# A graph kernel with the edges of both scatters laid out on 128 partitions in place of 125, and a last column of 20 rows

## The chip, the cores and the metric

The kernel runs on one core of a Trainium2 chip. The metric is the device time of one execution in microseconds, the median over several runs; less is better. Work is issued by five engines, each with its own instruction stream: TensorE (PE, with its weight load PEld), VectorE (DVE), ScalarE (ACT), GpSimd (POOL) and SyncE (SP, which here only starts transfers). Engines run side by side and wait for one another at semaphores. Gathers and scatters with computed row numbers ("indirect DMAs") are issued by POOL, one instruction for one index per partition, so at most 128 rows each.

## The reference

There are 12,500 nodes with 128 features and 212,500 directed edges `src -> dst` (100,000 drawn pairs in both directions and one loop per node, sorted by `dst`). Two layers follow one another, each with a residual and a layer norm:

```python
# layer 0: attention with two heads over the edges that end in a node
edge_attr = concat([cos((node_vec[src] - edge_weight) * time_w + time_b), edge_attr_64])
q, k, v = x @ Wq + bq, x @ Wk + bk, x @ Wv + bv
e = edge_attr @ We
alpha = sum(q[dst] * (k[src] + e), per head) / 8
a = softmax of alpha over the edges of one dst
x = layernorm(x + segment_sum((v[src] + e) * a, dst) + x @ Wskip + bskip)
# layer 1: two gated convolutions; here the sum runs over the edges that leave a node
for l in range(2):
    mask = sigmoid(concat([leaky(h[src] @ nb_w), leaky(h[dst] @ self_w)]) @ att_w + att_b)
    h = relu(segment_sum(mask * (h @ gcn_w)[dst], src) + gcn_b)
    total = total + h
out = layernorm(x + total)
```

## The kernel before

Nodes are held in 98 buckets of 128, one node per partition. For each of the two sums the edges are first sorted by bucket: every edge gets a row in a table in memory, so that 128 consecutive rows (a "tile") belong to one bucket and can be summed into it by a matmul with a one-hot matrix. There are at most 1760 tiles; four of them are a quad (`QUADS` = 440). The stages run one after the other, with a barrier between:

1. `node_tables`: q, k and v of all nodes; k and v go to a table in memory.
2. `bin_edges`: finds each edge's row for both sums and scatters the first table's records. The edges lie in SBUF as 125 partitions by 1700 columns. A *step* handles `STREAMS` = 5 columns, so there are 340 steps. A first loop counts edges per bucket (DVE makes one-hots, `one_hot`; PE adds them up in `ps_cnt`). A second loop, `rank`, finds the places: per step DVE makes two one-hots, PE ranks them with a triangular matrix (`before`, `rest`), DVE reads off the places and computes row numbers (`slot`, and a row number for the second table that stays in `late`). SP meanwhile loads the step's edge attributes and ACT copies the small fields into the record (`recs`, 68 words). POOL then issues five indirect scatters, one per column, of 125 records of 272 bytes into `rec0`. `slot` and `recs` have four buffers each; DVE, ACT and SP wait until the scatters of four steps ago have landed (`scattered`).
3. `attention`: goes over the 440 quads. SP loads the records of two quads at a time into `rec` (two buffers); POOL gathers their k and v rows (`a_g<-kvtab`, four gathers of 128 rows per quad, four buffers); DVE, PE and ACT do the attention. The second table's records are scattered here, between the gathers: `late` is taken four columns at a time by ACT (`take`, into `out_rec`, four buffers), and POOL issues four indirect scatters of 125 records of 8 bytes into `rec1` (`LATE` = 425 times four columns). POOL's program is in order and written out by hand: eight gathers for two quads, then two times four scatters.
4. `node_stage`, then twice `convolution` (POOL gathers `c_g<-ltab`, 128 rows per instruction) and `node_stage`.

`P` is 128, `EP` 125 and `EC` 1700. What the names of the trace carry ahead of a name (`b_`, `a_`, `c_`, `s_`) is the stage: binning, attention, convolution, node stage.

Of the kernel before, what the change touches and what calls it, by code (L numbers as in the profile page):

```python
# [22 lines left out]
P = 128  # L23
# [8 lines left out]
EP, EC = 125, E // 125  # L32
STREAMS = 5
STEPS = EC // STREAMS
# [12 lines left out]
SB = 7  # L47
# [8 lines left out]
assert EP * EC == E and STEPS * STREAMS == EC and NSTEP * SB == NB and STEPS % 4 == 0  # L56
# [62 lines left out]
def build(nc, a, out):  # L119
    top = ExitStack()  # L120
    with top:
# [23 lines left out]
        with ExitStack() as both:  # L145
            late = sb("late", [EP, EC, 3], I32, both)
# [167 lines left out]
def bin_edges(nc, st, a, c, late, rec0, btab):  # L314
# [11 lines left out]
    keys = two(sb, "keys", [EP, EC], I32)  # L326
    times = sb("times", [EP, EC])
    tmp = sb("tmp", [EP, EC], I32)
    bucket = two(sb, "bucket", [EP, EC], BF16)
    place = sb("place", [EP, EC])  # L330
    iota_b = sb("iota_b", [EP, NB], BF16)
    before = sb("before", [EP, EP], BF16)
    rest = sb("rest", [EP, EP], BF16)
    ones_b = sb("ones_b", [EP, EP], BF16)
    hot = [two(sb, f"hot{k}_", [EP, STREAMS, NB], BF16) for k in range(2)]
    cnt = two(sb, "cnt", [EP, STREAMS, NB])
    start = two(sb, "start", [EP, STREAMS, NB])
    bins = two(sb, "bins", [EP, 4, NB])
    tiles_i = sb("tiles_i", [EP, NB], I32)
# [7 lines left out]
    hit = two(sb, "hit", [EP, STREAMS, NB])  # L347
    posf = sb("posf", [EP, 2, STREAMS])
    pos = sb("pos", [EP, 2, STREAMS], I32)
    at_place = sb("at_place", [EP, 2, STREAMS], I32)  # L350
    at_tile = sb("at_tile", [EP, 2, STREAMS], I32)
    at_group = sb("at_group", [EP, STREAMS], I32)
    in_group = sb("in_group", [EP, STREAMS], I32)
    slot = [sb(f"slot{k}", [EP, STREAMS], I32) for k in range(4)]
    recs = [sb(f"recs{k}", [EP, STREAMS, R0]) for k in range(4)]
# [3 lines left out]

    edges_in, prep, prep_done, fill_done = sem("edges_in"), sem("prep"), sem("prep_done"), sem("fill_done")  # L360
# [15 lines left out]
    @block.sync  # L376
    def _(sp):
        sp.dma_start(keys[0][:], a["dst"].rearrange("(p c) -> p c", p=EP)).then_inc(edges_in, 16)
        sp.dma_start(keys[1][:], a["src"].rearrange("(p c) -> p c", p=EP)).then_inc(edges_in, 16)
        sp.dma_start(times[:], a["edge_weight"].rearrange("(p c) -> p c", p=EP)).then_inc(edges_in, 16)  # L380
        msgs = a["edge_attr_64"].rearrange("(p c) d -> p c d", p=EP)

        def turn(i):
            for u in range(4):
                wait_used(sp, scattered[u], 16 * STREAMS * i)
                sp.dma_start(recs[u][:, :, 4:R0], msgs[:, bass.ds((4 * i + u) * STREAMS, STREAMS), :]).then_inc(message_in[u], 16)

        turns(sp, 1, quarter, turn)
        sp.wait_ge(table_ready, 2)
        for k in range(2):  # L390
            sp.dma_start(btab[k].rearrange("(p c) -> p c", p=TP), bt_i[k][:]).then_inc(table_stored, 16)
        sp.wait_ge(table_stored, 32)

    @block.gpsimd
    def _(pool):
# [5 lines left out]
        with pool.Fori(0, quarter) as i:  # L401
            for u in range(4):
# [4 lines left out]
                for j in range(STREAMS):  # L407
                    nc.gpsimd.indirect_dma_start(  # L408
                        out=rec0, out_offset=bass.IndirectOffsetOnAxis(slot[u][:, j:j + 1].bitcast(U32), 0),
                        in_=recs[u][:, j, :], in_offset=None).then_inc(scattered[u], 16)  # L410
        for u in range(4):
            pool.wait_ge(scattered[u], 16 * STREAMS * quarter)

    @block.scalar
    def _(act):
        act.wait_ge(edges_in, 48)
        act.wait_ge(prep_done, 1)

        def turn(i):
            for u in range(4):  # L420
                wait_used(act, scattered[u], 16 * STREAMS * i)
                q = 4 * i + u
                nc.scalar.copy(recs[u][:, :, 0], cols(times, q))
                nc.scalar.copy(recs[u][:].bitcast(I32)[:, :, 1], cols(keys[1], q))
                nc.scalar.copy(recs[u][:, :, 2], cols(place, q)).then_inc(payload_ready, 1)

        turns(act, 1, quarter, turn)

    @block.tensor
    def _(pe):  # L430
        pe.wait_ge(prep_done, 1)

        for k in range(2):
            nc.tensor.matmul(ps_cnt[k][0:EP, 0:BINS], ones_b[:], flat(hot[k][1]), start=True, stop=True).then_inc(hot_used[k], 1)
        with pe.Fori(0, quarter) as i:
            for u in range(4):
                for k in range(2):
                    pe.wait_ge(hot_ready[k], 4 * i + (u + 1))
                    nc.tensor.matmul(ps_cnt[k][0:EP, 0:BINS], ones_b[:], flat(hot[k][u % 2]),
                                     start=False, stop=True, skip_group_check=True).then_inc(hot_used[k], 1)  # L440
        pe.wait_ge(start_ready, 1)
        for k in range(2):
            nc.tensor.matmul(ps_pos[k][0:EP, 0:BINS], c["ones"][0:1, 0:EP], start[k][0:1, :, :].rearrange("p s b -> p (s b)"), start=True, stop=True)
        with pe.Fori(0, quarter) as i:
            for u in range(4):

                for k in range(2):
                    pe.wait_ge(rank_hot_ready[k], 4 * i + (u + 1))
                    nc.tensor.matmul(ps_pos[k][0:EP, 0:BINS], before[:], flat(hot[k][u % 2]), start=False, stop=True,  # L449
                                     skip_group_check=True).then_inc(rank_ready[k], 1)  # L450

                for k in range(2):
                    pe.wait_ge(rank_read[k], 4 * i + (u + 1))
                    nc.tensor.matmul(ps_pos[k][0:EP, 0:BINS], rest[:], flat(hot[k][u % 2]), start=False, stop=True, skip_group_check=True)

    @block.vector
    def _(dve):
        dve.wait_ge(edges_in, 48)
# [7 lines left out]
        nc.vector.tensor_copy(iota_b[:], c["iota"][0:EP, 0:NB])  # L466
        nc.vector.tensor_scalar(before[:], c["iota"][0:EP, 0:EP], c["icol"][0:EP, 0:1], None, ALU.is_gt)
        nc.vector.tensor_scalar(rest[:], c["iota"][0:EP, 0:EP], c["icol"][0:EP, 0:1], None, ALU.is_le)
# [5 lines left out]
        def one_hot(k, u, q):  # L474
            return nc.vector.tensor_tensor(  # L475
                hot[k][u % 2][:], cols(bucket[k], q).unsqueeze(2).broadcast_to([EP, STREAMS, NB]),
                iota_b[:].unsqueeze(1).broadcast_to([EP, STREAMS, NB]), ALU.is_equal)

        def count(i):
            for u in range(4):  # L480
                for k in range(2):
                    wait_used(dve, hot_used[k], 4 * i + u)
                    one_hot(k, u, 4 * i + u).then_inc(hot_ready[k], 1)

        turns(dve, 1, quarter, count)
# [20 lines left out]
        def rank(i):  # L506
            for u in range(4):
                q = 4 * i + u
                cs = Chain(dve, pos_step, 28 * i + 7 * u)
                for k in range(2):  # L510
                    one_hot(k, u, q).then_inc(rank_hot_ready[k], 1)
                for k in range(2):
                    dve.wait_ge(rank_hot_ready[k], q + 1)
                    dve.wait_ge(rank_ready[k], q + 1)
                    nc.vector.tensor_tensor(flat(hit[k]), flat(hot[k][u % 2]), ps_pos[k][0:EP, 0:BINS], ALU.mult).then_inc(rank_read[k], 1)
                for k in range(2):
                    dve.wait_ge(rank_read[k], q + 1)
                    m = nc.vector.tensor_reduce(posf[:, k, :], hit[k][:], AX.X, ALU.add)
                    if k == 0:
                        m.then_inc(pos_step, 1)  # L520
                        cs.n += 1
                cs.then(m)
                cs.then(nc.vector.tensor_copy(pos[:], posf[:]))
                nc.vector.tensor_scalar(at_place[:], pos[:], P - 1, None, ALU.bitwise_and).then_inc(pos_step, 1)
                cs.n += 1
                cs.then(nc.vector.tensor_scalar(at_tile[:], pos[:], 7, None, ALU.logical_shift_right))

                nc.vector.scalar_tensor_tensor(cols(late, q)[:, :, 2], at_place[:, 1, :], float(MAX_TILES), at_tile[:, 1, :], ALU.mult, ALU.add)
                nc.vector.scalar_tensor_tensor(in_group[:], at_place[:, 0, :], float(GROUP), at_tile[:, 0, :], ALU.mult, ALU.add).then_inc(pos_step, 1)  # L530
                cs.n += 1
                cs.then(nc.vector.tensor_scalar(at_group[:], at_tile[:, 0, :], 3, None, ALU.logical_shift_right))
                wait_used(dve, scattered[u], 16 * STREAMS * i)
                nc.vector.scalar_tensor_tensor(slot[u][:], at_group[:], float(P * GROUP - GROUP), in_group[:],
                                               ALU.mult, ALU.add).then_inc(slot_ready, 1)
                assert cs.n == 7

        turns(dve, 1, quarter, rank)
# [9 lines left out]
def attention(nc, st, a, c, q_all, acc, kvtab, rec0, btab, late, rec1):  # L548
# [10 lines left out]
    LATE = EC // 4  # L559
# [806 lines left out]
```

## Time and profile before

| | us |
|---|---|
| median of 3 runs (13895.1 to 13897.95) | 13897.31 |
| span of the profiled execution | 16161.3 |
| `bin_edges`: loads and preparation, 320 to 353 | 33 |
| `bin_edges`: counting and start, 353 to 766 | 413 |
| `bin_edges`: ranks and scatters, 766 to 3328 | 2562 |
| `attention` while the second table is scattered, 3328 to 9516 | 6188 |
| `attention` after that, 9516 to 9715 | 199 |
| node stages and both convolutions, 9715 to 16161 | 6446 |

The profiled execution is 2264 us, or 16%, longer than the median of the runs; the trace does not tell in which stage a run without the profiler is shorter. Times of stages and instructions below are the profiled execution's. A "releaser" in a row is inferred from the number of the semaphore that was waited for. Stages use the same numbers again, so that in the attention a wait can be put down to a DMA of the binning stage: there `a_hotT <- DMA b_recs<-in_edge_attr` is ACT waiting for PE's transposes (`hot_turned`).

### The profile page before, as it was taken

How to read it: one execution, taken by the hardware profiler on the slowest of the kernel's cores; microseconds unless marked ns; L12 is line 12 of the kernel's file. 1: busy time of each engine (PE TensorE's matmuls, PEld its weight loads, DVE VectorE, ACT ScalarE, POOL GpSimd, SP SyncE). 2: the span in 40 equal slices, each digit the busy share in tenths (PEclk: the TensorE clock that was granted, in tenths of full speed). 3: DMA queues.
4: the chain of work that ended last, by engine and by line, in shares of the span. 5: the costliest groups of instructions: out<-in, count | busy, mean ns of one | idle time of the engine just before them, and what ended most of it. 6: DMA issues, size and time to landing. Idle time of an engine off the chain costs nothing. (4 is left out here: it accounts for less than half of the span.)

```text
span 16161.3 us, 179370 instructions
## 1 busy us (share of the span) xinstructions
PE 7528.3 (47%) x32950; PEld 6029.8 (37%) x32951; DVE 9695.1 (60%) x33227; ACT 3320.5 (21%) x9601; POOL 9239.5 (57%) x8701
## 2 busy tenths in 40 slices
PE   4933333346666666666566664333333343333331
PEld 3200000035555555555555564322222242222221
DVE  2966666656666666666666675555555555555556
ACT  0000000024444444444444440011111100000000
POOL 0077777766656666666666640366666606666663
PEclk8555555566666666766767675555555565555555
DMA  5022222222222222222222230112111311121113
GB/s 213 4 45 45 44 45 45 45 49 47 47 47 45 46 46 46 47 47 46 45 47 46 47 48 28 36 43 44 43 43 43 43 28 43 43 44 43 43 43 40
DMA packets 879818, 760.91 MB, mean 47 GB/s; under 512 B 661170, under 2 KB 714894, under 8 KB 879408
## 3 DMA queue, kind: packets, MB, share of 16 engines
q0 software_dynamic: 333120, 527.87, 16.4%
q1 hardware_dynamic: 518304, 169.68, 4.3%
q10 hardware_dynamic: 28368, 63.08, 1.0%
q8 instruction: 8, 0.13, 0.0%
q14 instruction: 18, 0.15, 0.0%
HBM read 601.47 MB, written 154.83 MB: 47 GB/s over the span
## 5 line engine op out<-in xcount | busy, mean ns | idle before, releaser
L1249 POOL DMA_INDIRECT c_g<-ltab,c_rec x3520 | 3352.3, 952 | 2902.3 <-issue 1105.2
L1283 PE MATMUL c_psA<-c_g,c_hot 128*128 128x128 f32 x7040 | 1821.9, 440 | 3602.8 <-DVE c_hot L1328 1976.8
L1283 PEld LDWEIGHTS c_psA<-c_g,c_hot 128*128 128x128 f32 x7040 | 1567.1, 328 | 3857.6 <-DVE acc L1325 2874.4
L667 POOL DMA_INDIRECT a_g<-kvtab,a_rec x1760 | 1747.9, 993 | 1974.3 <-DMA a_rec<-rec 1400.6
L408 POOL DMA_INDIRECT rec<-b_recs,b_slot x1700 | 2043.3, 1202 | 963.8 <-issue 958.4
L675 POOL DMA_INDIRECT rec<-a_out_rec x1700 | 2077.3, 1222 | 531.4 <-issue 517.0
L1303 DVE SCALAR_TENSOR_TENSOR c_junk<-iota,c_rec,regA 128x128 f32<-128x128 f32 x3520 | 1058.2, 349 | 1258.3 <-issue 910.0
L1325 DVE TENSOR_TENSOR acc<-acc,c_psA 128x128 f32 x3520 | 996.2, 283 | 1081.0 <-issue 913.4
L1328 DVE TENSOR_SCALAR c_hot<-iota,c_rec,c_gate 128x128 f32<-128x128 f32 x3520 | 1247.6, 357 | 0.0
L1257 ACT COPY c_rec<-c_records 128x8 f32 (+1 forms) x880 | 173.2, 197 | 4905.5 <-DVE c_hot L1328 2652.2
L449 PE MATMUL b_ps_pos<-b_hot,b_before 125*125 125x490 bf16 x680 | 423.9, 668 | 1600.7 <-DVE b_hot L475 1531.1
L785 PE MATMUL a_psT<-ident,a_rec 128*96 128x128 f32 x1760 | 404.6, 373 | 1547.3 <-ACT a_hotT L715 989.5
L726 ACT ACTIVATE a_sc<-a_miss,a_score 128x128 f32<-128x128 f32 x3520 | 1075.4, 389 | 18.6 <-DVE a_score L883 13.3
L943 DVE SCALAR_TENSOR_TENSOR acc<-acc,a_ex,a_psA 128x65 f32 x3520 | 837.7, 281 | 185.9 <-issue 138.6
L873 DVE TENSOR_TENSOR a_kk<-a_psE,a_g 128x512 f32<-128x512 f32 x440 | 301.5, 685 | 1029.4 <-DMA b_recs<-in_edge_attr 1023.8
L785 PEld LDWEIGHTS a_psT<-ident,a_rec 128*96 128x96 f32 x1760 | 240.5, 164 | 1688.3 <-ACT a_hotT L715 1079.2
L715 ACT COPY a_hotT<-a_psT 128x512 f32<-128x512 f32 x440 | 258.0, 586 | 2848.4 <-DMA b_recs<-in_edge_attr 1906.5
L475 DVE TENSOR_TENSOR b_hot<-b_bucket,b_iota_b 125x490 bf16<-125x490 bf16 x1360 | 821.1, 667 | 29.7 <-issue 29.4
L449 PEld LDWEIGHTS b_ps_pos<-b_hot,b_before 125*125 125x125 bf16 x680 | 122.2, 180 | 1903.1 <-DVE b_hot L475 1825.2
L793 PE MATMUL a_psE<-a_we,a_eaT 96*128 96x128 f32 x3520 | 803.8, 400 | 18.9 <-DVE a_vv L876 9.1
L812 PEld LDWEIGHTS a_psM<-a_mx,a_hotT 128*128 128x128 f32 x3520 | 669.4, 283 | 323.0 <-DVE a_mx L900 300.9
L803 PE MATMUL a_psQ<-regA,a_hotT 128*128 x3520 | 788.9, 401 | 0.0
(176 smaller groups left out, 15164.8 us busy)
## 6 DMA issues: line engine op xcount, KB each, us to landing
rec<-n_fill ACTq DMA_DIRECT2D x4, 14960.0 KB
a_rec<-rec SPq DMA_DIRECT2D x220, 272.0 KB
c_g<-ltab,c_rec POOLq DMA_INDIRECT x3520
b_recs<-in_edge_attr SPq DMA_DIRECT2D x340, 156.2 KB
a_g<-kvtab,a_rec POOLq DMA_INDIRECT x1760
rec<-b_recs,b_slot POOLq DMA_INDIRECT x1700
rec<-a_out_rec POOLq DMA_INDIRECT x1700
ltab<-s_trow SPq DMA_DIRECT2D x28, 451.5 KB
```

The costliest lines, as they stand in the source:

```text
L408: nc.gpsimd.indirect_dma_start(out=rec0, out_offset=bass.IndirectOffsetOnAxis(slot[u][:, j:j + 1].bitcast(U32), 0), in_=recs[u][:, j, :], ...
L475: return nc.vector.tensor_tensor(hot[k][u % 2][:], cols(bucket[k], q).unsqueeze(2).broadcast_to([EP, STREAMS, NB]), iota_b[:].unsqueeze(1) ...
L667: nc.gpsimd.indirect_dma_start(out=g[r][:, j, :], out_offset=None, in_=kvtab, in_offset=bass.IndirectOffsetOnAxis(idx, 0)).then_inc(gather ...
L675: nc.gpsimd.indirect_dma_start(out=rec1, out_offset=bass.IndirectOffsetOnAxis(out_rec[r][:, j, 2:3].bitcast(U32), 0), in_=out_rec[r][:, j, ...
L726: m = nc.scalar.activation(sc[:, j, h, :], miss[r % 2][:, j, :], ACT.Identity, bias=score[r % 2][:, j, h:h + 1], scale=1.0)
L793: m = nc.tensor.matmul(psE[:, j * D:(j + 1) * D], eaT[r % 2][:, j * P:(j + 1) * P], we[:], start=True, stop=True)
L943: nc.vector.scalar_tensor_tensor(at, at, ex[r % 2][:, 1, j, h:h + 1], sums(j)[:, h * HW:(h + 1) * HW], ALU.mult, ALU.add).then_inc(added, 1)
L1249: nc.gpsimd.indirect_dma_start(out=g[r][:, j, :], out_offset=None, in_=ltab, in_offset=bass.IndirectOffsetOnAxis(rec[r][:, j, 0:1].bitcast ...
L1283: m = nc.tensor.matmul(psA[r][:, j * D:(j + 1) * D], hot[r % 2][:, j, :], g[r][:, j, 0:D], start=True, stop=True)
L1303: m = nc.vector.scalar_tensor_tensor(junk[:, 4 * (r % 2) + j, :], c["iota"][:], rec[r][:, j, 1:2], s1, ALU.is_equal, ALU.mult, accum_out=z ...
L1325: nc.vector.tensor_tensor(at, at, psA[(r - 3) % 4][:, j * D:(j + 1) * D], ALU.add).then_inc(added, 1)
L1328: m = nc.vector.tensor_scalar(hot[p % 2][:, j, :], c["iota"][:], rec[p][:, j, 1:2], gate[p % 2][:, j:j + 1], ALU.is_equal, ALU.mult)
```

## The change

Edges are laid out on 128 partitions by 1660 columns, and the 20 edges that are left over stand in the first 20 partitions of one more column. `EC` becomes 1660, `STEPS` 333 in place of 340, and `LATE` 416 in place of 425. The other four columns of the last step, and the partitions from 20 on of its first, hold a key that belongs to no bucket; they are counted nowhere and not scattered. The loops over steps run 83 times four steps, and the last step is written out behind each loop on DVE, PE, ACT and POOL. In all there are 1661 scatters in each of the two stages where there were 1700: 1660 of 128 rows and one of 20.

```diff
-EP, EC = 125, E // 125
+EC = E // P
+LEFT = E - P * EC
 STREAMS = 5
-STEPS = EC // STREAMS
+STEPS = EC // STREAMS + 1
+COLS = STEPS * STREAMS
+NO_BUCKET = 127
...
-    keys = two(sb, "keys", [EP, EC], I32)
+    keys = two(sb, "keys", [P, COLS], I32)
...
-    recs = [sb(f"recs{k}", [EP, STREAMS, R0]) for k in range(4)]
+    recs = [sb(f"recs{k}", [P, STREAMS, R0]) for k in range(4)]
...
-        sp.dma_start(keys[0][:], a["dst"].rearrange("(p c) -> p c", p=EP)).then_inc(edges_in, 16)
-        sp.dma_start(keys[1][:], a["src"].rearrange("(p c) -> p c", p=EP)).then_inc(edges_in, 16)
-        sp.dma_start(times[:], a["edge_weight"].rearrange("(p c) -> p c", p=EP)).then_inc(edges_in, 16)
-        msgs = a["edge_attr_64"].rearrange("(p c) d -> p c d", p=EP)
+        sp.wait_ge(ends_set, 3)
+        for to, name in ((keys[0], "dst"), (keys[1], "src"), (times, "edge_weight")):
+            sp.dma_start(to[:, 0:EC], a[name][0:P * EC].rearrange("(p c) -> p c", p=P)).then_inc(edges_in, 16)
+            sp.dma_start(to[0:LEFT, EC:EC + 1], a[name][P * EC:E].rearrange("(p c) -> p c", p=LEFT)).then_inc(edges_in, 16)
+        msgs = a["edge_attr_64"][0:P * EC, :].rearrange("(p c) d -> p c d", p=P)
...
         turns(sp, 1, quarter, turn)
+        sp.wait_ge(scattered[0], 16 * STREAMS * quarter)
+        sp.dma_start(recs[0][0:LEFT, 0, 4:R0], a["edge_attr_64"][P * EC:E, :]).then_inc(message_in[0], 16)
...
+        pool.wait_ge(slot_ready, STEPS)
+        pool.wait_ge(payload_ready, STEPS)
+        pool.wait_ge(message_in[0], 16 * quarter + 16)
+        nc.gpsimd.indirect_dma_start(
+            out=rec0, out_offset=bass.IndirectOffsetOnAxis(slot[0][0:LEFT, 0:1].bitcast(U32), 0),
+            in_=recs[0][0:LEFT, 0, :], in_offset=None).then_inc(scattered[0], 16)
...
+        for t in keys:
+            nc.vector.memset(t[:, EC:COLS], NO_BUCKET * P).then_inc(ends_set, 1)
+        nc.vector.memset(times[:, EC:COLS], 0.0).then_inc(ends_set, 1)
...
-    LATE = EC // 4
+    LATE = EC // 4 + 1
...
-    out_rec = [sb(f"out_rec{k}", [EP, 4, 3], I32) for k in range(4)]
+    out_rec = [sb(f"out_rec{k}", [P, 4, 3], I32) for k in range(4)]
...
-            for j in range(4):
+            n, m = (1, LEFT) if not is_loop(q) and q == LATE - 1 else (4, P)
+            for j in range(n):
                 nc.gpsimd.indirect_dma_start(
-                    out=rec1, out_offset=bass.IndirectOffsetOnAxis(out_rec[r][:, j, 2:3].bitcast(U32), 0),
-                    in_=out_rec[r][:, j, 0:2].bitcast(F32), in_offset=None).then_inc(scattered[r], 16)
+                    out=rec1, out_offset=bass.IndirectOffsetOnAxis(out_rec[r][0:m, j, 2:3].bitcast(U32), 0),
+                    in_=out_rec[r][0:m, j, 0:2].bitcast(F32), in_offset=None).then_inc(scattered[r], 16)
```

On SP's queue, at the start of `bin_edges`, this stood (a row is line, operation, target and source, shape):

```order
L378 DMA b_keys<-in_dst 125x1700
L379 DMA b_keys<-in_src 125x1700
L380 DMA b_times<-in_edge_weight 125x1700
L386 DMA b_recs<-in_edge_attr 125x5x64 x4
```

and now stands:

```order
L384 DMA b_keys<-in_dst 128x1660
L385 DMA b_keys<-in_dst 20x1
L384 DMA b_keys<-in_src 128x1660
L385 DMA b_keys<-in_src 20x1
L384 DMA b_times<-in_edge_weight 128x1660
L385 DMA b_times<-in_edge_weight 20x1
L391 DMA b_recs<-in_edge_attr 128x5x64 x4
```

Each of the three loads has a second one of 20 words behind it, and the edge attributes of the first steps stand behind six loads in place of three.

On POOL, the scatter loop of `bin_edges` up to its end was this (a row's last number is how many such instructions follow one another):

```order
L403 REGISTER_ALU
L408 DMA rec<-b_recs,b_slot 225280x68 x5
L401 REGISTER_ALU
L401 COMPARE_AND_BRANCH
L147 UNCONDITIONAL_BRANCH
```

and is now this:

```order
L410 REGISTER_ALU
L415 DMA rec<-b_recs,b_slot 225280x68 x5
L408 REGISTER_ALU
L408 COMPARE_AND_BRANCH
L421 DMA rec<-b_recs,b_slot 225280x68
L150 UNCONDITIONAL_BRANCH
```

The loop keeps its five scatters per step; the one scatter of 20 rows stands behind it.

On POOL in `attention`, behind the loop that holds gathers and scatters, this stood:

```order
L686 REGISTER_ALU
L686 COMPARE_AND_BRANCH
L675 DMA rec<-a_out_rec 225280x2 x12
L693 UNCONDITIONAL_BRANCH
L693 ISA
L663 ISA
L667 DMA a_g<-kvtab,a_rec 128x257 x4
```

and now stands:

```order
L724 REGISTER_ALU
L724 COMPARE_AND_BRANCH
L713 DMA rec<-a_out_rec 225280x2 x5
L731 UNCONDITIONAL_BRANCH
L731 ISA
L700 ISA
L704 DMA a_g<-kvtab,a_rec 128x257 x4
```

The loop with scatters runs 103 times where it ran 105 times, the rest behind it is five scatters in place of twelve, and the loop of gathers alone runs two times more.

## Rows read from the trace of the kernel before

**Rows 1.** The page: span, and both scatters' groups among the costliest.
```profile
span 16161.3 us, 179370 instructions
...
L408 POOL DMA_INDIRECT rec<-b_recs,b_slot x1700 | 2043.3, 1202 | 963.8 <-issue 958.4
L675 POOL DMA_INDIRECT rec<-a_out_rec x1700 | 2077.3, 1222 | 531.4 <-issue 517.0
```
**Rows 2.** Busy time in windows: ranks and scatters, attention with and without scatters.
```profile
766.00:3328.00 2562.00, 845.26 (x1356) 243.27 (x1356) 1582.63 (x4412) 137.41 (x1008) 2043.32 (x1700) 0.50 0.22 44
3328.00:9516.00 6188.00, 3803.06 (x20308) 3486.62 (x20308) 3854.40 (x11826) 2563.80 (x6349) 3763.51 (x3397) 0.69 0.22 46
9516.00:9715.00 199.00, 130.50 (x812) 120.58 (x812) 154.57 (x499) 98.36 (x234) 62.70 (x66) 0.74 0.44 65
```
**Rows 3.** The timeline over one step of `rank`: start us, length us, engine.
```profile
1506.23 1.19 POOL L408 DMA_INDIRECT rec<-b_recs,b_slot  x1 [0.30 <-issue]
...
1506.40 1.25 DVE L475 TENSOR_TENSOR b_hot<-b_bucket,b_iota_b 125x490 bf16<-125x490 bf16 x2
...
1511.08 0.16 DVE L532 TENSOR_SCALAR b_at_group<-b_at_tile 125x5 int32<-125x5 int32 x1
...
1513.70 1.19 POOL L408 DMA_INDIRECT rec<-b_recs,b_slot  x1 [0.30 <-issue]
1513.73 0.17 DVE L534 SCALAR_TENSOR_TENSOR b_slot<-b_at_group,b_in_group 125x5 int32<-125x5 int32 x1 [2.49 <-DMA rec<-b_recs,b_slot]
```
**Rows 4.** Tile views: ns of one indirect DMA, min/median/max; one scatter, both gathers.
```profile
L408 POOL DMA_INDIRECT rec<-b_recs,b_slot x1700: 1183/1190/2057, 766.6 to 3326.3; - x189
...
L667 POOL DMA_INDIRECT a_g<-kvtab,a_rec x1760: 941/949/2430, 3342.2 to 9657.4; - x196
...
L1249 POOL DMA_INDIRECT c_g<-ltab,c_rec x3520: 939/947/1073, 10266.5 to 15979.5; - x196
```
**Rows 5.** The DMA view of 1500 to 1600 us, in `rank`: packets by size, queue, scatters.
```profile
DMA packets 11967, 4.57 MB, mean 46 GB/s; under 512 B 11303, under 2 KB 11303, under 8 KB 11967
...
q0 software_dynamic: 3192, 2.34, 12.9%
...
rec<-b_recs,b_slot POOLq DMA_INDIRECT x67
```
**Rows 6.** The same view of 11000 to 11500 us, in a convolution with gathers alone.
```profile
DMA packets 10564, 21.83 MB, mean 44 GB/s; under 512 B 5280, under 2 KB 5280, under 8 KB 10564
...
c_g<-ltab,c_rec POOLq DMA_INDIRECT x330
```
**Rows 7.** The timeline over two quads of the attention with scatters: POOL, and ACT's wait.
```profile
6029.57 1.32 POOL L667 DMA_INDIRECT a_g<-kvtab,a_rec  x1 [7.01 <-DMA a_rec<-rec]
...
6039.15 0.94 POOL L667 DMA_INDIRECT a_g<-kvtab,a_rec  x1 [0.30 <-issue]
6040.40 1.22 POOL L675 DMA_INDIRECT rec<-a_out_rec  x1 [0.30 <-issue]
...
6050.99 1.18 POOL L675 DMA_INDIRECT rec<-a_out_rec  x1 [0.30 <-issue]
...
6053.14 0.59 ACT L715 COPY a_hotT<-a_psT 128x512 f32<-128x512 f32 x1 [11.53 <-DMA b_recs<-in_edge_attr]
...
6059.22 1.17 POOL L667 DMA_INDIRECT a_g<-kvtab,a_rec  x1 [7.04 <-DMA a_rec<-rec]
```
**Rows 8.** POOL's timeline in the attention behind the last scatter, six quads apart.
```profile
9568.00 1.20 POOL L667 DMA_INDIRECT a_g<-kvtab,a_rec  x1 [8.86 <-DMA a_rec<-rec]
...
9628.39 1.04 POOL L667 DMA_INDIRECT a_g<-kvtab,a_rec  x1 [10.41 <-issue]
```
**Rows 9.** The timeline at the start of `bin_edges`: first load issued, first use.
```profile
320.01 0.30 SPq L378 DMA_DIRECT2D b_keys<-in_dst  x1
...
341.70 1.29 DVE L460 COPY late<-b_keys 125x1700 int32<-125x1700 int32 x1 [28.08 <-DMA b_times<-in_edge_weight]
```
**Rows 10.** Groups of 353 to 747 us: the counting loop's one-hots.
```profile
L475 DVE TENSOR_TENSOR b_hot<-b_bucket,b_iota_b 125x490 bf16<-125x490 bf16 x680 | 393.9, 665 | 0.1
```

More of the change, by code:

```diff
@@ L145, in build @@
         with ExitStack() as both:
-            late = sb("late", [EP, EC, 3], I32, both)
+            late = sb("late", [P, COLS, 3], I32, both)
             with ExitStack() as st:
@@ L324, in two @@
         return [f(f"{name}{k}", *more) for k in range(2)]
-    keys = two(sb, "keys", [EP, EC], I32)
[L327 to L339, printed above, removed]
+    keys = two(sb, "keys", [P, COLS], I32)
+    times = sb("times", [P, COLS])
+    tmp = sb("tmp", [P, COLS], I32)
+    bucket = two(sb, "bucket", [P, COLS], BF16)
+    place = sb("place", [P, COLS])
+    iota_b = sb("iota_b", [P, NB], BF16)
+    before = sb("before", [P, P], BF16)
+    rest = sb("rest", [P, P], BF16)
+    ones_b = sb("ones_b", [P, P], BF16)
+    hot = [two(sb, f"hot{k}_", [P, STREAMS, NB], BF16) for k in range(2)]
+    cnt = two(sb, "cnt", [P, STREAMS, NB])
+    start = two(sb, "start", [P, STREAMS, NB])
+    bins = two(sb, "bins", [P, 4, NB])
+    tiles_i = sb("tiles_i", [P, NB], I32)
     TP = 111
@@ L346, in bin_edges @@
     bt_i = two(sb, "bt_i", [TP, tcols], I32)
[L347 to L354, printed above, removed]
-    recs = [sb(f"recs{k}", [EP, STREAMS, R0]) for k in range(4)]
+    hit = two(sb, "hit", [P, STREAMS, NB])
+    posf = sb("posf", [P, 2, STREAMS])
+    pos = sb("pos", [P, 2, STREAMS], I32)
+    at_place = sb("at_place", [P, 2, STREAMS], I32)
+    at_tile = sb("at_tile", [P, 2, STREAMS], I32)
+    at_group = sb("at_group", [P, STREAMS], I32)
+    in_group = sb("in_group", [P, STREAMS], I32)
+    slot = [sb(f"slot{k}", [P, STREAMS], I32) for k in range(4)]
+    recs = [sb(f"recs{k}", [P, STREAMS, R0]) for k in range(4)]
     ps_cnt = [st.enter_context(nc.psum_tensor(f"b_ps_cnt{k}", [P, 512], F32)) for k in range(2)]
@@ new lines, in rank @@
+        def rank(i, u):
+            for k in range(2):
+                pe.wait_ge(rank_hot_ready[k], 4 * i + (u + 1))
+                nc.tensor.matmul(ps_pos[k][0:P, 0:BINS], before[:], flat(hot[k][u % 2]), start=False, stop=True,
+                                 skip_group_check=True).then_inc(rank_ready[k], 1)
+            for k in range(2):
+                pe.wait_ge(rank_read[k], 4 * i + (u + 1))
+                nc.tensor.matmul(ps_pos[k][0:P, 0:BINS], rest[:], flat(hot[k][u % 2]), start=False, stop=True, skip_group_check=True)
@@ L444, in _ @@
         with pe.Fori(0, quarter) as i:
             for u in range(4):
[L447 to L454, printed above, removed]
+                rank(i, u)
@@ L540, in _, with rank_four @@
+        def rank_four(i):
+            for u in range(4):
+                rank(i, u)
+        turns(dve, 1, quarter, rank_four)
+        rank(quarter, 0)
         for k in range(2):
@@ L757, in _ @@
         first = (LATE - 5) // 4
-        assert 4 * first + 5 == LATE
         body(0, 0, 1, None)
@@ L763, in _ @@
                 body(4 * i + (2 + r), (2 + r) % 4, 2 * i + (2 + r // 2) if r % 2 == 0 else None, i + (5 + r) // 4)
-        with act.Fori(first, (QUADS - 2) // 4) as i:
+        for q in range(4 * first + 2, 4 * first + 6):
+            body(q, q % 4, q // 2 + 1 if q % 2 == 0 else None, (q + 3) // 4 if q + 3 < LATE else None)
+        with act.Fori(first + 1, (QUADS - 2) // 4) as i:
             for r in range(4):
```

124 lines of the change are left out of this document (67 added, 57 removed).

## The prediction

> **What bounds the kernel now.** I read the page first. Two of its costliest groups are the two scatters that the change touches: 1700 indirect DMAs each, 1202 and 1222 ns of POOL's time in the mean, and behind most of them idle time that is put down to "issue", which means that POOL waited for nothing [rows 1]. Then the windows, stage by stage: in the scatter stage of `bin_edges` POOL is busy 2043 of 2562 us, DVE 1583 and PE 845; in the attention nobody is busy for more than 63% of the time [rows 2]. So the two stages need to be read apart.
>
> In the scatter stage the timeline shows POOL issuing one scatter after the other, 1.19 us each and 0.30 us between them, 7.47 us for the five of a step. DVE's work for a step runs from the one-hots at 1506.40 to 1511.24; with the 0.17 us of the slot numbers that is 5.0 us, and then it idles 2.49 us until the scatter of four steps ago has landed and its buffer is free [rows 3]. PE and ACT are shorter still. POOL's issue is the bound, by 2.5 us a step; the whole stage is 2562 us for 1700 scatters, 1.507 us each, of which 1.49 are the regular case and 0.017 hiccups.
>
> In the attention POOL's two quads are a cycle of 29.65 us: eight gathers (6029.57 to 6040.1), eight scatters (6040.40 to 6052.2), then 7.04 us of waiting for the records of the next quads [rows 7]. That wait could mean that the scatters cost nothing. They do cost: behind the last scatter, with the same work on all other engines, six quads take 60.4 us, 20.1 us for two, and POOL then waits 9 to 10 us in place of 7 [rows 8]. With scatters it is 29.1 us in the mean (6188 us over 425 quads [rows 2]). The reason stands in the same rows: ACT waits 11.53 us for PE's transposes and gets on at 6053.14, 1.0 us behind the last scatter's end; the reload of the records comes behind that, and POOL's next gather 6 us later [rows 7]. So PE gives nothing on while POOL scatters. I can't see why, only that the end of the scatters releases the cycle.
>
> **The price of a scatter of 128 rows.** This decides nearly everything, and the trace has no such scatter. The nearest rows from both sides: the scatter of 125 rows takes 1.190 us in the median, scaled by its rows (128/125) 1.219; the gathers of 128 rows on the same queue take 0.949 and 0.947, though their rows are 1028 and 516 bytes long [rows 4]. Bytes are thus not the price. The packets tell which row is nearer. In a convolution 330 gathers make 10564 packets, 32 each, and half of them, 16, are of 2 to 8 KB: 128 rows in sixteen equal parts [rows 6]. In the scatter stage 67 scatters make 3192 packets, 48 each, though they move half the bytes; only 664 of all packets there are of 2 to 8 KB, ten for each scatter, and so some 38 are small [rows 5]. I take 0.947 us for 128 rows, and keep 1.219 as the other end.
>
> The Trainium skill has the rule ("DMA: Bandwidth & Descriptors", the section on why a DMA increments its semaphore by 16): a transfer runs on the largest number up to 16 of DMA engines that divides its outer dimension, so on 5 for 125 rows and on 16 for 128. By that rule, the trace agrees: ten packets of 25 half-rows on five. The same section speaks against the change in an exception: some direct copies issued by POOL are spread over all sixteen with a rounded-up share for each, and if that held here, 125 rows would already be as well spread as 128, and the time would be that of the rival "no shorter" below; ten large packets in place of sixteen [rows 5] speak against it.
>
> **The sum**, against the span of 16161 us.
> - Scatter stage: 1660 scatters of 0.947 + 0.30 + 0.017 = 1.264 us are 2098 us, and the one of 20 rows at most 1.3, so 2100 in place of 2562: -462. Of this 59 are the 39 scatters fewer (39 x 1.507) and 403 the shorter ones. Cover: a step of POOL becomes 6.3 us, DVE's 5.0 stay below it. The step behind the loop waits for nothing new: its buffer is free four steps early, some 25 us. Bounds: 1.219 in place of 0.947 makes 2550, -12.
> - Attention, scatters shorter: the same 0.243 us on eight scatters is 1.94 us per two quads; 1660 / 8 = 207.5 such turns: -403. Bounds: nothing, if POOL's wait of 7.04 us grows by the same amount; or all of the 9.0 us by which a turn with scatters is longer (29.1 - 20.1). I take the first-named since the cycle runs through the end of the scatters.
> - Attention, nine quads without scatters: 9 x 9.0 / 2 = -40.
> - Counting: 680 one-hots take 393.9 us [rows 10], 1.159 us per step; seven steps: -8.
> - Loads: the three arrays are there 21.7 us after the first issue [rows 9]. Three small loads more cost an issue each (0.30, so +1); an even split may save up to two thirds of the way (5 of 16 parts in place of one, -14). I take -6.
> - Three memsets of five columns, the last step's code behind the loops, two runs more of POOL's loop of gathers: +2 in all. The extra load of 20 rows on SP waits for a scatter that landed long before, and only the bucket table stands behind it, which is needed after the stage.
>
> Sum: -462 - 403 - 40 - 8 - 6 + 2 = -917, span 15244. The median of the runs before is 13897, 2264 less than the span, and no row tells which stage is shorter without the profiler. If all shrink alike, -917 is -789 (13108); if POOL's issue keeps its time, 12980. I predict 13030.
>
> **Rivals.**
> - *PE's standstill goes too* (14%). It comes with scatters of 125 rows and not with gathers of 128; if the small packets cause it, a turn falls from 29.1 to about 21 (POOL's own 16 issues are then 8 x 1.25 + 8 x 1.26 = 20.1, as long as the other engines' 20.1). For: [rows 8]. Against: the binning stage has the same scatters, and there DVE and PE run on without a gap beyond their buffers. 207.5 x 8.1 in place of 403 makes -2195 in all: 11700 to 12010.
> - *The attention hides it* (12%): POOL's wait takes the 1.94 us. For: it does wait. Against: the turn without scatters. -514: 13380 to 13455.
> - *No shorter* (15%): the price doesn't hang on the split. At 1.190 us only the counts gain: -59 - 40 - 8 - 6 = -113, 13784 to 13800 (10%); at 1.219 by rows -12 in the scatter stage, and in the attention 8 x 0.03 x 207.5 = +50 against -40, so no change (5%). Against: gathers of twice the row length at one price, and the packets.
> - *Slower* (3%): filling sixteen queues costs more than filling five. The scatter stage is longer than now from 1.507 x 1700 / 1660 - 0.317 = 1.226 us per scatter on. As a price, the gathers' spread from median to longest (1.073 / 0.947 = 1.13 [rows 4]) on 1.190 makes 1.35: 205 us more in the scatter stage and 8 x 0.16 x 207.5 - 40 = 226 in the attention, about 14290. Gathers already fill sixteen, at 0.947.
>
> My forecast has 56%. Two profiled numbers carry it (0.243 us, 1661 times in each of two stages), and both stages have a floor near by: DVE's 5.0 us per step, and 20.1 us per turn.
>
> **Range and chances.** From 12250, which takes in part of the first rival, to 13800, the dear end of the third. About 0.2% (28 us) is what a measurement can tell from no change. Faster by more: my forecast, the first two rivals and most of the third, 0.91; the same 0.05; slower 0.04.
>
> **What would show it.** Median of the scatters near 0.95 us, and 32 packets for each in place of 48; POOL's window of the scatter stage at 2100 us, with DVE's wait for the slot down from 2.5 to about 1.2 us; a turn of two quads at 27.5 us. Medians at 1.19 or more make the prediction wrong at its first step; a turn at 29 or at 21 us makes the attention's term wrong. The scatter stage at some 1700 us would mean that DVE had become its bound.

## The result, and the profile after

The changed kernel takes 13094.5 us (median of 4 runs, 13089.29 to 13099.47) where the kernel before takes 13896.2 (4 runs, 13893.69 to 13897.95): a ratio of 0.9425, with a 95% interval of 0.9414 to 0.9435. That is 802 us less; the prediction had 867 less, 13030. The profiled execution of the changed kernel has a span of 13087.5 us, so unlike the one before it is as long as a run.

On the page of the changed kernel both scatters are shorter in the mean than in [rows 1], but neither is at the 0.95 us that was forecast:

```profile
span 13087.5 us, 178806 instructions
...
L415 POOL DMA_INDIRECT rec<-b_recs,b_slot x1660 | 1705.3, 1027 | 931.1 <-issue 919.5
...
L713 POOL DMA_INDIRECT rec<-a_out_rec x1661 | 1661.3, 1000 | 506.4 <-issue 440.2
```

Its tile views (ns, min/median/max) tell why. The medians are near the 0.947 of the prediction, 0.958 and 0.959 us in place of the 1.190 of [rows 4]; the means of 1.027 and 1.000 come from a tail. The last row is the single scatter of 20 rows:

```profile
L713 POOL DMA_INDIRECT rec<-a_out_rec x1661: 879/959/1517, 2997.6 to 7278.2; - x185
L415 POOL DMA_INDIRECT rec<-b_recs,b_slot x1660: 954/958/2445, 746.1 to 2956.3; - x185
L421 POOL DMA_INDIRECT rec<-b_recs,b_slot x1: 879/879/879, 2957.5 to 2957.5; - x1
```

Its windows answer to [rows 2]; the last one is the node stages and convolutions, which the change doesn't touch:

```profile
746.00:2959.00 2213.00, 775.99 (x1328) 138.22 (x1327) 1529.76 (x4321) 134.58 (x987) 1706.18 (x1661) 0.50 0.19 50
2959.00:7280.00 4321.00, 3230.04 (x19880) 2986.89 (x19881) 3687.03 (x11587) 2521.13 (x6217) 3290.81 (x3326) 0.76 0.26 65
7280.00:7560.00 280.00, 191.90 (x1243) 177.47 (x1241) 228.05 (x739) 150.49 (x358) 95.00 (x98) 0.78 0.42 77
7560.00:13087.00 5527.00, 2238.10 (x9098) 1948.82 (x9098) 3532.53 (x15688) 502.41 (x1969) 3342.57 (x3521) 0.52 0.23 47
```

That last stretch took 6446 us in the profiled execution of before and 5527 here, with the same code. The execution of before was thus slow by itself. A second profile of that kernel (the first experiment) is what the stages are compared with below.

The timeline over one step of the scatter stage answers to [rows 3]: four scatters of a step are regular, and the first takes 1.39 us.

```profile
1504.97 0.96 POOL L415 DMA_INDIRECT rec<-b_recs,b_slot  x1 [0.30 <-issue]
1505.99 0.17 DVE L566 SCALAR_TENSOR_TENSOR b_slot<-b_at_group,b_in_group 128x5 int32<-128x5 int32 x1 [1.86 <-DMA rec<-b_recs,b_slot]
...
1506.12 1.25 DVE L504 TENSOR_TENSOR b_hot<-b_bucket,b_iota_b 128x490 bf16<-128x490 bf16 x2
...
1506.23 1.39 POOL L415 DMA_INDIRECT rec<-b_recs,b_slot  x1 [0.30 <-issue]
...
1507.54 1.25 DVE L547 TENSOR_TENSOR b_hit<-b_hot,b_ps_pos 128x490 f32<-128x490 bf16 x2 [0.17 <-PE b_ps_pos L470]
...
1507.93 0.95 POOL L415 DMA_INDIRECT rec<-b_recs,b_slot  x1 [0.30 <-issue]
...
1512.97 1.39 POOL L415 DMA_INDIRECT rec<-b_recs,b_slot  x1 [0.30 <-issue]
```

From 1506.23 to 1512.97 a step is 6.74 us, not 6.3. DVE begins the two one-hots 0.11 us ahead of the scatter (in [rows 3] it began them 0.17 behind it), and the scatter ends at 1507.62, 0.25 us behind the pair. The first one-hot of the pair by itself, from the timeline of 1506.13 to 1506.2:

```profile
1506.12 0.67 DVE L504 TENSOR_TENSOR b_hot<-b_bucket,b_iota_b 128x490 bf16<-128x490 bf16 x1
```

It ends at 1506.79 and the scatter 0.83 us behind that, though the second one-hot runs to 1507.37. The products (`b_hit`) at 1507.54 are as long as the one-hots, but read one of their inputs from PSUM; the scatter that begins within them takes 0.95.

In the DMA view of 1500 to 1600 us, which answers to [rows 5], 76 scatters now make 2397 packets, 32 each in place of 48:

```profile
q0 software_dynamic: 2397, 2.61, 8.1%
...
rec<-b_recs,b_slot POOLq DMA_INDIRECT x76, 2.2
```

POOL's timeline in the attention (against [rows 7]) shows the next turn of two quads beginning 20.83 us later, and POOL waits for nothing in it. Of [rows 7]'s wait of 7 us for the records nothing is left.

```profile
5014.76 0.98 POOL L704 DMA_INDIRECT a_g<-kvtab,a_rec  x1 [0.30 <-issue]
5016.04 1.39 POOL L704 DMA_INDIRECT a_g<-kvtab,a_rec  x1 [0.30 <-issue]
...
5025.23 1.00 POOL L713 DMA_INDIRECT rec<-a_out_rec  x1 [0.30 <-issue]
...
5034.32 0.96 POOL L713 DMA_INDIRECT rec<-a_out_rec  x1 [0.30 <-issue]
5035.59 0.98 POOL L704 DMA_INDIRECT a_g<-kvtab,a_rec  x1 [0.31 <-issue]
```

At the start of `bin_edges` the loads have landed 8.9 us after the first issue ([rows 9]: 21.7):

```profile
320.77 0.36 SPq L384 DMA_DIRECT2D b_keys<-in_dst  x1
...
329.71 1.29 DVE L489 COPY late<-b_keys 128x1665 int32<-128x1665 int32 x1 [8.97 <-DMA b_times<-in_edge_weight]
```

### The profile page after: what moved, and what is told of

The parts are those of the page before. It is cut to its first block and busy times, and to the rows that moved or that the text cites. A ratio compares the mean times of both kernels' runs of the same rounds, so it can differ in the third digit from the quotient of the medians.

```text
span 13087.5 us, 178806 instructions
## 1 busy us (share of the span) xinstructions
PE 6940.2 (53%) x32908; PEld 5429.3 (41%) x32909; DVE 9447.8 (72%) x33125; ACT 3327.0 (25%) x9571; POOL 8451.4 (65%) x8623
## 3 DMA queue, kind: packets, MB, share of 16 engines
q0 software_dynamic: 303424, 524.13, 17.7%
## 5 line engine op out<-in xcount | busy, mean ns | idle before, releaser
L415 POOL DMA_INDIRECT rec<-b_recs,b_slot x1660 | 1705.3, 1027 | 931.1 <-issue 919.5
L713 POOL DMA_INDIRECT rec<-a_out_rec x1661 | 1661.3, 1000 | 506.4 <-issue 440.2
L470 PE MATMUL b_ps_pos<-b_hot,b_before 128*128 128x490 bf16 x666 | 388.6, 589 | 1321.7 <-DVE b_hot L504 1321.7
L868 PE MATMUL a_psA<-a_wv,a_hot 128*128 128x130 f32 x3520 | 597.9, 322 | 667.3 <-DVE a_wv L968 666.3
L504 DVE TENSOR_TENSOR b_hot<-b_bucket,b_iota_b 128x490 bf16<-128x490 bf16 x1332 | 801.7, 663 | 29.4 <-issue 29.0
L868 PEld LDWEIGHTS a_psA<-a_wv,a_hot 128*128 128x128 f32 x3520 | 521.4, 226 | 723.8 <-DVE a_wv L968 723.8
L851 PE MATMUL a_psM<-a_mx,a_hotT 128*128 128x2 f32 x3520 | 601.2, 293 | 372.9 <-DVE a_mx L939 371.8
L851 PEld LDWEIGHTS a_psM<-a_mx,a_hotT 128*128 128x128 f32 x3520 | 565.8, 244 | 508.3 <-DVE a_mx L939 506.3
L832 PE MATMUL a_psE<-a_we,a_eaT 96*128 96x128 f32 x3520 | 679.4, 353 | 0.0
L842 PE MATMUL a_psQ<-regA,a_hotT 128*128 x3520 | 649.1, 346 | 0.4 <-issue 0.4
```

What stands on the lines that cost most here:

```text
L415: nc.gpsimd.indirect_dma_start(out=rec0, out_offset=bass.IndirectOffsetOnAxis(slot[u][:, j:j + 1].bitcast(U32), 0), in_=recs[u][:, j, :], ...
L713: nc.gpsimd.indirect_dma_start(out=rec1, out_offset=bass.IndirectOffsetOnAxis(out_rec[r][0:m, j, 2:3].bitcast(U32), 0), in_=out_rec[r][0:m ...
L851: m = nc.tensor.matmul(psM[:, 2 * j:2 * j + 2], hotT[p][:, j * P:(j + 1) * P], mx[p % 2][:, j + 1, :], start=True, stop=True)
L868: m = nc.tensor.matmul(sums(j), hot[p][:, j, :], wv[p % 2][:, j, :, :].rearrange("p h w -> p (h w)"), start=True, stop=True)
```

## The experiments

Unless another kernel is named, the edits are on the changed kernel.

**The kernel before, profiled again.** No edit.

> The kernel before, profiled once more. Theory 1: the long turns of the attention (29.1 us for two quads, PE giving nothing on while POOL scatters) and the 16% by which the profiled execution was longer than the other runs belong to that one execution. Then this span is near 13895 us, the node stages and convolutions take 5527 us as in the changed kernel (they took 6446), the scatter stage stays at about 2560, and a turn of two quads is POOL's own 16 issues, 8 x 1.25 + 8 x 1.49 = 21.9 us and up to 1 us of hiccups, about 22.9. Theory 2: they belong to the kernel with 125 rows, and the change has ended them. Then a turn is again some 29 us, the attention with scatters some 6000 us, and the span over 15000.

The span is 13884.1 us. Its windows:

```profile
766.00:3323.00 2557.00, 846.30 (x1356) 244.92 (x1355) 1580.45 (x4412) 137.39 (x1008) 2038.46 (x1700) 0.50 0.22 44
3323.00:8157.00 4834.00, 3369.89 (x20308) 3138.79 (x20308) 3813.51 (x11826) 2580.23 (x6351) 3785.61 (x3396) 0.75 0.27 60
8157.00:8357.00 200.00, 130.64 (x812) 121.29 (x812) 154.75 (x499) 97.05 (x232) 62.57 (x67) 0.72 0.46 73
8357.00:13884.00 5527.00, 2235.57 (x9098) 1946.48 (x9098) 3537.70 (x15688) 502.54 (x1969) 3342.75 (x3521) 0.52 0.21 47
```

One turn of its attention on POOL, up to the start of the next:

```profile
5028.14 1.37 POOL L667 DMA_INDIRECT a_g<-kvtab,a_rec  x1 [0.30 <-issue]
...
5039.06 1.22 POOL L675 DMA_INDIRECT rec<-a_out_rec  x1 [0.30 <-issue]
...
5051.27 1.38 POOL L667 DMA_INDIRECT a_g<-kvtab,a_rec  x1 [0.30 <-issue]
```

This turn is 23.1 us, sixteen issues one behind the other; the mean is 22.7 (4834 us over 425 quads). Theory 1 holds: the turns of 29 us, and PE's standstill in them, belong to that one execution, and the other runs of this kernel lie between 13882 and 13898 us. The scatter stage is the same in both profiles (2557 and 2562). This gives the ledger of the change by stages, in us:

| | before | after | difference | forecast |
|---|---|---|---|---|
| up to the first scatter | 766 | 746 | -20 | -14 |
| scatter stage | 2557 | 2213 | -344 | -462 |
| attention | 4834 + 200 | 4321 + 280 | -433 | -443 |
| the rest | 5527 | 5527 | 0 | 0 |
| sum | 13884 | 13087 | -797 | -917 (with +2 of extras) |

**125 rows in the scatter stage alone.**

```diff
-                        out=rec0, out_offset=bass.IndirectOffsetOnAxis(slot[u][:, j:j + 1].bitcast(U32), 0),
-                        in_=recs[u][:, j, :], in_offset=None).then_inc(scattered[u], 16)
+                        out=rec0, out_offset=bass.IndirectOffsetOnAxis(slot[u][0:125, j:j + 1].bitcast(U32), 0),
+                        in_=recs[u][0:125, j, :], in_offset=None).then_inc(scattered[u], 16)
```

> The changed kernel with 125 rows in each of the 1660 scatters of the scatter stage (the records of partitions 125 to 127 are left out, so the output misses those edges); the attention's scatters keep 128. Theory 1, the price hangs on the rows per DMA engine (125 rows: five engines with 25 each; 128: sixteen with 8): the scatter's median goes from 0.958 back to 1.190 us and its packets from 32 to 48, a step from 6.74 to 7.47 us, the stage from 2213 to about 2500 and the kernel from 13094 to about 13380. Theory 2, the price goes by the rows in all: 125 rows cost 0.936, and the kernel stays at 13094 or comes below it.

It takes 13384.4 us, ratio to the kernel before 0.9637 (0.9622 to 0.9652). The tile view and the DMA view of 1500 to 1600 us:

```profile
L415 POOL DMA_INDIRECT rec<-b_recs,b_slot x1660: 1182/1187/2059, 746.1 to 3242.3; - x185
```
```profile
q0 software_dynamic: 3206, 2.34, 12.8%
...
rec<-b_recs,b_slot POOLq DMA_INDIRECT x67, 2.9
```

Three rows fewer make each scatter 0.229 us dearer, with 48 packets again. The stage is 2499 us (746 to 3245): 286 of the 344 us are the shorter scatter, and 58 are left for the 39 scatters that are no more (59 forecast).

**125 rows in the attention alone.** `(4, P)` becomes `(4, 125)` in `scatter`.

> The changed kernel with 125 rows in each of the 1660 scatters of the attention (the second table misses the records of partitions 125 to 127); the scatter stage keeps 128. Theory 1, POOL's issue is the attention's bound: each scatter is 0.23 us longer, a turn of two quads goes from 20.8 to about 22.7 us, the attention with scatters from 4321 to about 4710, the kernel from 13094 to about 13480. Theory 2, the prediction's rival that the small packets make PE stand still: a turn of 29 us, the kernel near 14800. Theory 3, the attention hides its scatters: turn and time unchanged, 13094.

It takes 13483.0 us, ratio 0.9707 (0.9692 to 0.9722); the median of the scatter is 1.181, and the attention takes 4721 + 276 us, 396 more than in the changed kernel. The time is 3 us from theory 1's 13480; PE's standstill didn't come back with the 125 rows, and nothing hid them. Of the 433 us in the ledger 37 are left for the nine quads without scatters (40 forecast). That agreement is luck: the forecast took 9.0 us a turn from the slow execution, and in the second profile five turns behind the last scatter take 97.9 us, 19.6 each beside 22.7 with scatters.

```profile
8188.83 0.94 POOL L667 DMA_INDIRECT a_g<-kvtab,a_rec  x1 [9.71 <-issue]
...
8286.75 1.06 POOL L667 DMA_INDIRECT a_g<-kvtab,a_rec  x1 [10.27 <-DMA a_rec<-rec]
```

At that price nine quads are 14 us. Where the other 23 come from isn't shown; the same attention code takes 4601, 4612 and 4592 us in the changed kernel, the run with 125 rows in the scatter stage and the run further down with DVE's wait one instruction earlier, so some ten of them can be differences between runs.

**Other numbers of rows.** The edits are the same two places, with 120 and 124, and with 64 and 126.

> The changed kernel with 120 rows in each of the 1660 scatters of the scatter stage and 124 in each of the attention (the records of the partitions above are left out). Divided evenly over the largest number of engines up to 16, 120 rows are fifteen times 8, 124 are four times 31. Theory 1, the price goes by the rows per engine, from 0.958 us at 8 and 1.187 at 25 that is 13.5 ns for each: 120 rows cost 0.958 as 128 do, 124 rows 0.958 + 23 x 0.0135 = 1.27; the scatter stage stays at 2213, the attention with scatters grows from 4321 by 0.31 x 1660 to about 4830, the kernel is near 13600. Theory 2, a number of rows that doesn't go into sixteen equal parts costs a flat 0.23 us more: both cost 1.19, and the kernel is near 13770. Theory 3, the price goes by all rows: both are at or below 0.958, and the kernel at or below 13094.

> The changed kernel with 64 rows in each of the 1660 scatters of the scatter stage and 126 in each of the attention (the records of the partitions above are left out). 64 rows are sixteen times 4, 126 are fourteen times 9. Theory 1, 13.5 ns for each row of one engine: 64 rows cost 0.90, 126 rows 0.972; the scatter stage is near 2120, the attention with scatters near 4345, the kernel near 13030. Theory 2, a flat 0.23 us more for what doesn't go into sixteen equal parts: 126 rows cost 1.19 and the kernel is near 13480, with 64 rows at 0.958. Theory 3, by all rows, from 128 at 0.958 and the rest of an issue fixed at the 0.85 that 13.5 ns per row leave: 64 rows near 0.90, 126 rows just below 0.958.

The two take 13705.8 and 13030.7 us, one run each; theory 1 had 13600 and 13030. Medians of the tile views in us, with the split that the rule cited in the prediction gives (a record has 272 bytes in the scatter stage and 8 in the attention):

| rows | engines x rows | scatter stage | attention | expected by theory 1 |
|---|---|---|---|---|
| 64 | 16 x 4 | 0.892 | | 0.90 |
| 128 | 16 x 8 | 0.958 | 0.959 | |
| 126 | 14 x 9 | | 0.978 | 0.972 |
| 120 | 15 x 8 | 0.993 | | 0.958 |
| 125 | 5 x 25 | 1.187 | 1.181 | |
| 124 | 4 x 31 | | 1.317 | 1.27 |

**DVE's wait one instruction earlier.** This tests where the tail of the scatter stage comes from.

```diff
+            wait_used(dve, scattered[u], 16 * STREAMS * i)
             cs.then(nc.vector.tensor_scalar(at_group[:], at_tile[:, 0, :], 3, None, ALU.logical_shift_right))
-            wait_used(dve, scattered[u], 16 * STREAMS * i)
```

> The changed kernel with DVE's wait for the free slot buffer put one instruction earlier, ahead of the group number in place of behind it; nothing else is moved, and the output is the same. DVE's two one-hots of the next step then begin some 0.2 us later behind the landing of the old scatters. In the changed kernel they begin 0.1 us ahead of a step's first scatter, and that scatter takes 1.39 us and ends 0.25 us behind them. Theory 1, the running one-hots hold the scatter, and one that has begun before them is not held: the first scatter of a step takes 0.96 us, a step 6.74 - 0.43 = 6.3 us, the stage 2213 - 332 x 0.37 (not every step has the longest hiccup) = about 2090, the kernel about 12970. Theory 2, ACT's three copies or SP's load of the edge attributes, which begin in the same 0.1 us and stay where they are, hold it: the first scatter stays at 1.39 us, the kernel at 13094.

It takes 12991.8 us, ratio 0.9354 (0.9341 to 0.9366). The stage is 2125 us (746 to 2871), and one step of the timeline reads:

```profile
1508.36 0.17 DVE L566 SCALAR_TENSOR_TENSOR b_slot<-b_at_group,b_in_group 128x5 int32<-128x5 int32 x1
1508.46 0.96 POOL L415 DMA_INDIRECT rec<-b_recs,b_slot  x1 [0.30 <-issue]
1508.49 1.25 DVE L504 TENSOR_TENSOR b_hot<-b_bucket,b_iota_b 128x490 bf16<-128x490 bf16 x2
```

The scatter now begins 0.03 us ahead of the one-hots and takes 0.96. ACT's copies and SP's load still come with the landing, so they aren't the cause. The stage lost 88 us of the 123 expected: counted over the trace, 86 scatters still begin within a one-hot and are held, where 328 are in the changed kernel.

**The same wait three instructions earlier.** It stands ahead of the second table's row numbers.

> The changed kernel with DVE's wait for the free slot buffer three instructions earlier, ahead of the second table's row numbers, in place of one instruction. The wait one instruction earlier gave a stage of 2125 us; 83 first scatters, one in four steps, still took 1.24 us there, since the one-hots of that step began 0.25 us ahead of them. Theory 1: with some 0.3 us more of delay those begin behind the scatter too, all scatters take 0.96 us, the stage is 2125 - 27 = about 2098 and the kernel near 12965. Theory 2: the one-hots then run into the next scatter of the step, or DVE's chain gets too long for the step (its wait of 1.3 us falls below nothing only from 1.3 us more on): the stage stays at 2125 or grows.

It takes 13034.2 us, ratio 0.9386 (0.9373 to 0.9399): theory 2. The stage grew to 2155 us; in the timeline the one-hots now begin ahead of the next scatter of the step, which takes 1.06.

```profile
1502.10 1.25 DVE L504 TENSOR_TENSOR b_hot<-b_bucket,b_iota_b 128x490 bf16<-128x490 bf16 x2 [0.35 <-issue]
1502.54 1.06 POOL L415 DMA_INDIRECT rec<-b_recs,b_slot  x1 [0.30 <-issue]
```

The one-hots weren't shifted into a gap, they met the next scatter: 302 scatters are held again, each for less. What a shift gains hangs on where it lets the two meet.

**The one-hots' second input in PSUM.** The order stays as it is.

```diff
+        nc.vector.tensor_copy(ps_iota[:, 0:NB], c["iota"][0:P, 0:NB])
...
-        def one_hot(k, u, q):
+        def one_hot(k, u, q, nb=iota_b[:]):
...
-                iota_b[:].unsqueeze(1).broadcast_to([P, STREAMS, NB]), ALU.is_equal)
+                nb.unsqueeze(1).broadcast_to([P, STREAMS, NB]), ALU.is_equal)
...
-                one_hot(k, u, q).then_inc(rank_hot_ready[k], 1)
+                one_hot(k, u, q, ps_iota[:, 0:NB]).then_inc(rank_hot_ready[k], 1)
```

> The changed kernel with the row of bucket numbers that the one-hots of the rank loop are compared with read from PSUM in place of SBUF (in float32; the counting loop's one-hots stay as they are); order, waits and output are the same, so that a step's one-hots still begin 0.1 us ahead of its first scatter. Theory 1, a one-hot holds POOL since it reads both its inputs from SBUF: with one of them in PSUM the first scatter takes 0.96 us in place of 1.39, a step 6.3 us, the scatter stage is near 2100 and the kernel near 12980. Theory 2, any running instruction of DVE of that length holds a scatter that begins behind it: the first scatter stays at 1.39, the kernel at 13094. If the one-hots get longer by it, DVE's work of a step of about 5 us still lies below 6.3.

It takes 12976.0 us (12973.58 to 12977.56), ratio 0.9345 (0.933 to 0.9359), the fastest kernel here. The scatter's group on its page, the stage's window, and a step of its timeline:

```profile
L416 POOL DMA_INDIRECT rec<-b_recs,b_slot x1660 | 1592.4, 959 | 932.6 <-issue 858.2
```
```profile
746.00:2844.00 2098.00, 772.75 (x1328) 138.14 (x1327) 1538.69 (x4320) 134.58 (x987) 1592.17 (x1660) 0.50 0.20 53
```
```profile
1517.11 0.17 DVE L568 SCALAR_TENSOR_TENSOR b_slot<-b_at_group,b_in_group 128x5 int32<-128x5 int32 x1 [1.36 <-DMA rec<-b_recs,b_slot]
1517.25 1.24 DVE L506 TENSOR_TENSOR b_hot<-b_bucket,b_ps_iota 128x490 bf16<-128x490 f32 x2
1517.35 0.96 POOL L416 DMA_INDIRECT rec<-b_recs,b_slot  x1 [0.30 <-issue]
```

The one-hots still begin 0.10 us ahead of the scatter and run as long as before, and the scatter takes 0.96: the mean is down to 0.959, about the median. So what held POOL is not that DVE was busy, but its second input. The edit moves that input and also makes it float32 in place of bf16; the traces tell which of the two matters. In the attention of the changed kernel DVE's instructions are float32, and a gather that begins within one with both inputs in SBUF is held all the same, here to 5017.43, 0.84 us behind DVE's end; so what counts is where the second input lies:

```profile
5015.90 0.69 DVE L905 TENSOR_TENSOR a_hot<-a_rec,iota 128x512 f32<-128x512 f32 x1 [0.16 <-DVE a_dd L958]
```

The gather is the 1.39 us at 5016.04 shown above. Counted over both stages of the changed kernel, 698 scatters and gathers take over 0.1 us more than their median, and 697 of them begin within a DVE instruction that reads both its tensors from SBUF; 609 of these end within 0.01 us of 0.83 (scatters) or 0.82 us (gathers) behind that instruction. Of those that begin within another DVE instruction or none, the longest takes 1.07. The stage is 2098 us, the 1660 x 1.264 of the prediction.

## Why the prediction was right, and where it was off

**The price of 128 rows** was right: 0.947 taken from the gathers, 0.958 measured, 32 packets. It carries both large terms, and both single-stage experiments gave it back (286 and 396 us). The uneven split behind it was read rightly as five parts of 25 rows, though its ten large packets are of 16 and 9 rows and not of halves; the number of packets, which the prediction took for the sign, isn't the price (see the last section).

**The scatter stage** was mis-sized: -344 in place of -462. Its counts came out (58 for 59). Its shorter scatters gave 286 for 403: 0.229 us in place of 0.243 makes 380, and about 94 were lost to the held scatters. (In the changed kernel 1660 x (1.027 - 0.958) = 115 us lie above the median; with 125 rows, by the page's mean of 1.200, 1660 x (1.200 - 1.187) = 22.) The prediction took DVE's 5.0 us as covered because a step of POOL is longer, and left at nothing what the two engines do to each other where they overlap. Length wasn't the matter: the slot wait was 1.86 us and DVE was never the bound. But when the scatters get shorter, the landing that releases DVE (2.2 us after the issue in place of 2.9) moves against the next scatter's start, and the one-hots got ahead of it.

The Trainium skill has the rule ("SBUF — State Buffer", the section "SBUF: two separate sides"): a DVE instruction with two SBUF inputs and a GpSimd instruction that reads SBUF exclude each other, and the one that begins first has the ports for its whole length. By that rule, the trace agrees for POOL behind DVE (1.39 in place of 0.96, and 0.96 with one input in PSUM). It doesn't, as far as the recorded starts tell, for DVE behind POOL: one-hots that began 0.03 us into a scatter took their usual 1.25.

**The attention** came out in its size, -433 for -443, with the wrong reason. The prediction read from [rows 7] that PE gives nothing on while POOL scatters, and that the end of the scatters releases the cycle. In an undisturbed execution POOL waits for nothing; its sixteen issues are the turn, before and after. Both readings let a turn lose what its eight scatters lose, so the term held by luck, and the 40 us for the nine quads did too. The rival "PE's standstill goes too" had nothing to take away, "the attention hides it" falls with the 125-row experiment, "no shorter" with the median, and "slower" as well.

**Loads and counting** gave -20 for -14: the loads 12.8 us (6 taken, 14 the bound), the rest is counting. That the even split sped up the loads wasn't tested by itself.

**The step from span to runs** covered part of the mis-sizing. The prediction took 13030, between 13108, where all stages are stretched alike, and 12980, where POOL's issue keeps its time. The second profile bears out the latter: the scatter stage is as long as in the first, and the attention (6387 to 5034 in all) and the rest (6446 to 5527) are shorter. From that profile's span the full sum would have given 12967, 128 us off in place of 65; that the forecast came nearer is luck.

What made the first execution of before slow stays open. The attention has a tail as well: 1661 x (1.000 - 0.959) = 68 us of the scatters and 1760 x (0.979 - 0.946) = 58 us of the gathers lie above their medians. By the count above it is the same hold for most of it (61 and 51 us fall on those that begin within a DVE instruction with both inputs in SBUF); no run moved an input there, so what it would give back isn't shown.

## What to carry to other kernels

Give an indirect DMA a number of rows that divides evenly over sixteen engines, even if a short last one must be written out: here three rows more were 0.23 us less, 1660 times in each of two stages that POOL's issue bounds. A shorter instruction on one engine changes what another engine does beside it; look for DVE instructions with two SBUF inputs at the place where POOL's next issue will begin, and put one input in PSUM where it fits (here the scatter stage went from 2213 to 2098 us). And where a profiled execution is 16% longer than the runs, as the one before was, its waits need not be those of the runs: take a second profile before working out where the time goes, or compare a stage that no change touches.

## What was not expected of the hardware

- A one-hot of DVE with both inputs in SBUF, begun 0.1 us before a scatter, made POOL's issue 1.39 us in place of 0.96, ending 0.83 us behind that one-hot, though a second one followed it at once; with one input in PSUM, 0.96.
- The number of packets is not the price. Queue 0 has 303424 packets over the whole execution whether the attention's scatters, with records of 8 bytes, have 128 rows, 125 or (in the run with 120 and 124) 124, while their median goes from 0.959 to 1.181 and 1.317.
- A scatter of 124 rows takes 1.317 us, one of 126 takes 0.978 and one of 64 takes 0.892: fewer rows can be dearer by a third.
